# A fused adaLN, state-space and mixture-of-experts block: ten exponentials of one half are put behind the last gelu, five of the other half behind the step's end

## The chip, the cores and the metric

One core of a Trainium2 chip. The metric is the device time of one execution in microseconds (us); the lower, the better. The kernel is written with explicit semaphores: each engine runs its own list of instructions in the order in which they are written, and waits only on semaphores.

## The reference

`x` is 32 sequences of 256 tokens of width 128, fp32. Cut to what matters:

```python
h = layernorm(x) * (1 + ca) + sa
xz = h @ in_proj_w.T + in_proj_b;  xc, z = halves of xz
xs = silu(conv4(xc))
Bm, Cm = xs @ B_w.T + B_b, xs @ C_w.T + C_b            # 32 wide
dt = clip(softplus(xs @ dt_w.T + dt_b), 0.001, 0.2)
for t in 256 tokens:                                   # per sequence, 128 x 32 states
    state = clip(state * exp(dt_t * A) + dt_t * B_t * x_t, -10, 10)
    y_t = C_t . state
o = layernorm(y * silu(z) @ out_w.T + out_b + h) * g + beta
x = x + ga * o
h2 = layernorm(x) * (1 + cb) + sb
moe = top-2 of 8 experts of  gelu(h2 @ Wu[e]) @ Wd[e],  plus a shared expert
x = x + gb * (shared + moe)
```

## The kernel before

**Stages and steps.** The 256 tokens are cut into 16 chunks of 16 tokens (of all 32 sequences). A loop over steps `c` from -2 to 17 works on five stages at once, each for another chunk: `norm` (chunk c+2), `prep` (c+1: projection, convolution, dt, the decays), `scan` (c), `post` (c-1: output projection and second norm) and `ffn` (c-2: nine experts, the shared one is number 0). Each step has 16 places, `k` = 0 to 15, one for each token of the scan. Every engine runs its own `body(c)` over the places, in which `if k == ...` lines place its part of each stage. The order is written out by hand, in `WORK` for TensorE and the one PSUM tile `work`, in `DECAYS_AT`, `EXP_TABLE_AT` and `UP_AT` for the scalar engine.

**Decays.** `decay[128, token, n]` = exp(dt * A[:, n]) is made by the scalar engine, one exponential per `n` (32 of them) and half chunk (8 tokens by 32 sequences, 256 columns). Half 0 serves places 0 to 7 of the next step, half 1 places 8 to 15. An entry `(k, half, lag, n0, n1)` of `DECAYS_AT` says: at place `k` make the exponentials `n0` to `n1` of that half, for the chunk of the next step if `lag` is 1. TensorE turns them into the scan's PSUM tile token by token (`turn_decays(k + 1)` at place k, `turn_decays(0)` of the next chunk at place 15). `turn_decays` of places 0 and 8 first waits for all 32 exponentials of the half:

```python
if k % HT == 0:
    pe.wait_ge(decay_made[k // HT], N * (q + 1))
```

**Experts.** `up(e)` on TensorE (two 512-column products into the two tiles `up_ps`) stands at place `UP_AT[e]` = 1, 2, 3, 6, 7, 8, 11, 12, 13 and waits until gelu `e - 1` has emptied the same tile. The scalar engine's `gelu(e)` stands at the same place. `down<e>` is one to two places later. Gelu, exponential and silu are in different table sets, so the engine reloads a table (`ACT_TABLE_LOAD`) where it changes; `exp_table()` (L522) loads the set of exp and ln by hand at the places of `EXP_TABLE_AT`.

**Around the end of a step.** TensorE at place 14: `add_inputs(14)`, `read_out(13)`, `turn2` (transposes of `h2`), `turn_decays(15)`, `down8`. At place 15: `add_inputs(15)`, `read_out(14)`, `logits`, `turn_decays(0)` of the next chunk, `turn` (transposes of `h`). At place 0: `add_inputs(0)`, `read_out(15)`, `xc`, `turn_decays(1)`. `read_out(0)` at place 1 waits for `y_kept`, the scalar engine's copy of `y_ps`, then come `turn_next`, `turn_decays(2)` and `up(0)`; at place 2 `xc_next`, which waits for the copy of `turn_next`, `turn_decays(3)` and `up(1)`, which waits for gelu 0.

The scalar engine before, from place 8 on: gelu 5, table, half 0's exponentials 0 to 7, 7 to 17 (place 9), 17 to 28 (10), 28 to 32 (11), gelu 6 (11), copy of `dtx0` (12), gelu 7 (12), gelu 8 (13), copy of `turn2` (14), table (15), copy of `turn` (15), half 1's exponentials 0 to 9 (15); then the copies of `xc` and `y_ps` and exponentials 9 to 17 at place 0, 17 to 19 at place 1, gelu 0.

Of the kernel before, what the change touches and what calls it, by code (L numbers as in the profile page):

```python
# [29 lines left out]
NB, L, D, N, K = 32, 256, 128, 32, 4  # L30
F, E, MOD = 256, 8, 6
P = 128
T = 16
# [21 lines left out]

DECAYS_AT = [(15, 1, 1, 0, 9), (0, 1, 0, 9, 17), (1, 1, 0, 17, 19), (5, 1, 0, 19, 26), (6, 1, 0, 26, N),
             (8, 0, 1, 0, 7), (9, 0, 1, 7, 17), (10, 0, 1, 17, 28), (11, 0, 1, 28, N)]
EXP_TABLE_AT = (5, 8, 15)  # L60

# [28 lines left out]
def active(stage, c):  # L92

    return not isinstance(c, int) or 0 <= c - LAG[stage] < CH
# [9 lines left out]
def work_count(name, c):  # L104

    n = 0
    for _, _, stage, use in WORK:
        n += active(stage, c)
        if use == name:
            return work_before(c) + n  # L110
    raise KeyError(name)
# [8 lines left out]
def adaln_block(nc, x, in_w, in_b, conv_w, conv_b, a_log, b_w, b_b, c_w, c_b, dt_w, dt_b, out_w, out_b,  # L120
                ln_g, ln_beta, wg, wu, wd, c_t, wmod, out):
    ctx = ExitStack()
    with ctx:
# [382 lines left out]
        def _(act):  # L506
# [9 lines left out]
            def settle():  # L516

                act.wait_ge(started, 1)

            def exp_table():  # L520

                act.preload_act_table_set("natural_log_exp_and_others")  # L522

            def full(name, c):
                act.wait_ge(work_full, work_count(name, c))

            def decays(half, q, n0, n1):

                if n0 == 0:
                    act.wait_ge(dt_done, q + 1)  # L530
                    if not isinstance(q, int) or q >= 1:
                        act.wait_ge(decay_turned, HALVES * (T * (q - 1) + HT * (half + 1)))
                for n in range(n0, n1):
                    tokens = slice(half * HT * NB, (half + 1) * HT * NB)
                    nc.scalar.activation(decay[:, tokens, n], dt[:, tokens], ACT.Exp, scale=neg_a[:, n:n + 1]).then_inc(decay_made[half], 1)  # L535

            def gelu(e, q):
                for f in range(FT):
                    act.wait_ge(up_done[f], EX * q + e + 1)
                    if f == 0 and (e >= HBUF or not isinstance(q, int) or q >= 1):  # L540

                        old = (e - HBUF, q) if e >= HBUF else (e - HBUF + EX, q - 1)
                        act.wait_ge(work_full, work_count(f"down{old[0]}", old[1] + 2))
                    nc.scalar.activation(hid[:, e % HBUF, f, :], up_ps[f][:, :], ACT.Gelu).then_inc(gelu_done[f], 1)  # L544

            def dtx_half(half, q):

                if not isinstance(q, int) or q >= 1:
                    act.wait_ge(added, HALVES * (T * (q - 1) + HT * (half + 1)))
                nc.scalar.activation(dtx_tok[:, 2 * half:2 * half + 2, :],  # L550
                                     work[:, 0:2 * D].rearrange("p (j d) -> p j d", d=D), ACT.Copy).then_inc(work_read, 1)

            def body(c):
                norm, prep, scan, post, ffn = (active(s, c) for s in STAGES)
                later = not isinstance(c, int)
                for k in range(T):
                    if k == 14 and post:
                        full("turn2", c)
                        nc.scalar.activation(h2_t[:, :], work[:, :], ACT.Copy).then_inc(work_read, 1)
                    if k == 0 and prep:  # L560
                        full("xc", c)
                        if later or c >= 0:
                            act.wait_ge(conv_step, 2 * K * (c + 1))
                        nc.scalar.activation(xc[:, 2 * NB:2 * NB + TOK], work[:, :], ACT.Identity,
                                             bias=in_b_sb[:, 0:1]).then_inc(work_read, 1)
                    if k == 1 and prep:
                        full("turn_next", c)
                        nc.scalar.activation(h_t[:, TOK:], work[:, 0:NB], ACT.Copy).then_inc(work_read, 1)
                    if k == 0 and post:
                        q = c - 1  # L570
                        act.wait_ge(y_done, T * (q + 1))
                        if later or q >= 1:
                            act.wait_ge(work_full, work_count("turn_y", c - 1))
                        nc.scalar.activation(y_tok[:, :, :], y_ps[:, :, :], ACT.Copy).then_inc(y_kept, 1)  # L574
                    if k == 4 and prep:

                        q = c + 1
                        full("z", c)
                        if later or q >= 2:
                            act.wait_ge(work_read, work_count("turn_y", c))  # L580
                        settle()
                        nc.scalar.activation(z_act[:, q % 2, :], work[:, :], ACT.Silu,
                                             bias=in_b_sb[:, 1:2]).then_inc(work_read, 1)
                    if k == 12 and prep:
                        full("dtx0", c)
                        dtx_half(0, c + 1)

                    if ffn and k in UP_AT and k in EXP_TABLE_AT:
                        gelu(UP_AT.index(k), c - 2)
                    if k in EXP_TABLE_AT and (prep or k == T - 1 and (norm or post)):  # L590
                        exp_table()
                    if k == 15 and norm:
                        full("turn", c)
                        nc.scalar.activation(h_t[:, 0:TOK], work[:, :], ACT.Copy).then_inc(work_read, 1)  # L594
                    if k == 1 and ffn:
                        q = c - 2
                        act.wait_ge(gap_done, q + 1)
                        nc.scalar.activation(rt[:, 1, :], rt[:, 0, :], ACT.Exp).then_inc(gap_exp, 1)
                    for at, half, lag, n0, n1 in DECAYS_AT:
                        if at == k and (prep if lag else scan):  # L600
                            decays(half, c + lag, n0, n1)
                    if k == 5 and prep:

                        q = c + 1
                        act.wait_ge(work_read, work_count("dt", c))
                        nc.scalar.activation(dt_raw[:, :], dt_raw[:, :], ACT.Exp).then_inc(dt_exp_done, 1)
                        act.wait_ge(dt_exp_done, q + 1)
                        nc.scalar.activation(dt_raw[:, :], dt_raw[:, :], ACT.Ln, bias=1.0).then_inc(dt_log_done, 1)
                    if ffn and k in UP_AT and k not in EXP_TABLE_AT:
                        gelu(UP_AT.index(k), c - 2)  # L610
                    if k == 2 and scan:
                        full("dtx1", c)
                        dtx_half(1, c)
                    if k == 3 and prep:

                        q = c + 1
                        act.wait_ge(conv_step, 2 * K * q + 2 * K - 1)
                        if later or q >= 1:
                            act.wait_ge(work_full, work_count("c1", c))
                            act.wait_ge(dtx_done, q)  # L620
                        for i in range(P // ROWS):
                            last = nc.scalar.activation(  # L622
                                xs[:, :].rearrange("p (j i s b) -> p i j s b", j=NT, i=P // ROWS, s=SPT)[:, i],
                                cv[:, :].rearrange("p (j s i b) -> p i j s b", j=NT, i=P // ROWS, s=SPT)[:, i],
                                ACT.Silu, bias=conv_b_sb[:, 0:1])
                        last.then_inc(xs_done, 1)

            macros(act, body)

        @block.vector  # L630
# [491 lines left out]
```

## Time and profile before

| | |
|---|---|
| median of 3 runs | 1489.48 us (1487.82 to 1490.13) |
| the profiled execution | 1491.29 us, its span 1489.4 us |
| TensorE busy | 90% of the span, mean granted clock 0.954 |
| VectorE, scalar engine, GpSimd busy | 66%, 63%, 49% |
| one step in the middle | about 87 us |
| chain that ended last | 60% TensorE, 30% scalar engine |

A row of the timeline gives start, duration, engine, line, operation, output and inputs, the number of instructions merged, and in brackets the idle time before them with what ended it. PE is TensorE, ACT the scalar engine, DVE VectorE, POOL GpSimd; PEclk is the granted clock as a share of full speed (1.00 is 2.4 GHz, 0.50 is 1.2 GHz).

### The profile page before, as it was taken

What the parts mean: (1) busy time and instruction counts of PE and PEld (TensorE: products, weight loads), DVE (VectorE), ACT (ScalarE), POOL (GpSimd) and SP (SyncE); (2) the same over time, 40 slices, a digit from 0 to 9 for tenths busy, and PEclk for the clock granted to TensorE, in tenths of its full rate; (3) what the DMA queues carried; (4) which work ended last, traced back from release to release, by engine and by line L of the source; (5) the groups of instructions that cost most, each with busy time, mean ns of one, the idle gap of its engine ahead of it and who ended that gap; (6) DMA issues with size and microseconds to landing.
All of it is one profiled execution on the core that took longest, in us unless ns stands there. A gap on an engine that the chain in (4) does not pass through costs nothing.

```text
span 1489.4 us, 35298 instructions
## 1 busy us (share of the span) xinstructions
PE 1340.8 (90%) x14164; PEld 991.2 (67%) x14164; DVE 981.9 (66%) x2376; ACT 937.2 (63%) x1667; POOL 724.1 (49%) x619
## 2 busy tenths in 40 slices
PE   2388799999999999999999999999999999999987
PEld 0266667677676767767676776767676676777655
DVE  3377867576667757676776767677576667767541
ACT  1885677565767756576675657677565767753331
POOL 2534435636365563636556363645636365532363
PEclk7599999999999999999999999999999999999999
DMA  3000000000000000000000000000000000000000
GB/s 105 15 1 9 10 7 9 16 9 16 1 13 12 9 16 8 15 3 12 13 9 16 9 16 2 16 9 9 16 9 16 2 8 9 9 9 9 8 7 8
DMA packets 31460, 18.46 MB, mean 12 GB/s; under 512 B 4929, under 2 KB 30913, under 8 KB 31041
## 3 DMA queue, kind: packets, MB, share of 16 engines
q1 hardware_dynamic: 30000, 15.58, 3.8%
q8 instruction: 112, 1.84, 0.5%
q10 hardware_dynamic: 1296, 0.63, 0.2%
q14 instruction: 52, 0.42, 0.1%
HBM read 12.00 MB, written 4.19 MB: 11 GB/s over the span
## 4 chain that ended last, share of the span: by engine, by line
PE 60%; ACT 30%; DVE 4%; issue 4%; POOL 1%; DMA 0%; ACTq 0%; POOLq 0%; DVEq 0%
ACT decay L535 22%; PE up_ps L1044 16%; PE work L1031 13%; PE scan_ps L930 10%; PE scan_ps L950 8%; PE y_ps L969 5%; PE work L976 2%; ACT L544 2%; DVE state L729 1%; PE work L1006 1%; ACT hid L544 1%; ACT L522 1%; PE work L1016 1%; ACT L622 1%; PE work L1023 1%
## 5 line engine op out<-in xcount | busy, mean ns | idle before, releaser
L535 ACT ACTIVATE decay<-dt,neg_a 128x256 f32<-128x256 f32 x1024 | 537.8, 713 | 0.6 <-DVE dt L813 0.2
L720 DVE TENSOR_TENSOR scan_ps<-scan_ps,state 128x512 f32<-128x512 f32 x512 | 332.8, 693 | 171.8 <-PE scan_ps L930 169.7
L489 POOL TENSOR_TENSOR acc<-acc,scaled 128x512 f32<-128x512 f32 x128 | 163.3, 1276 | 502.8 <-DVE scaled L744 499.4
L729 DVE TENSOR_SCALAR state<-scan_ps 128x512 f32<-128x512 f32 x512 | 329.8, 686 | 81.4 <-PE scan_ps L950 79.5
L544 ACT ACTIVATE hid<-up_ps 128x512 f32<-128x512 f32 x288 | 167.4, 596 | 340.4 <-PE up_ps L1044 340.0
L1044 PE MATMUL up_ps<-h_t,wu_sb 128*128 128x512 f32 x576 | 295.8, 639 | 37.3 <-ACT hid L544 37.3
L930 PEld LDWEIGHTS scan_ps<-ident,decay 128*128 128x128 f32 x2048 | 244.5, 148 | 109.2 <-issue 59.3
L930 PE MATMUL scan_ps<-ident,decay 128*128 128x128 f32 x2048 | 298.3, 288 | 19.8 <-ACT decay L535 13.3
L1031 PE MATMUL work<-wd_sb,hid 128*128 128x128 f32 x2304 | 284.8, 277 | 4.6 <-DVE scaled L744 3.9
L1031 PEld LDWEIGHTS work<-wd_sb,hid 128*128 128x128 f32 x2304 | 272.4, 193 | 12.2 <-issue 5.5
L950 PE MATMUL scan_ps<-dtx_tok,b_rows 32*128 32x128 f32 x4096 | 232.6, 297 | 20.7 <-DVE scan_ps L720 20.3
L950 PEld LDWEIGHTS scan_ps<-dtx_tok,b_rows 32*128 32x128 f32 x4096 | 181.2, 186 | 90.6 <-DVE scan_ps L720 55.5
L1044 PEld LDWEIGHTS up_ps<-h_t,wu_sb 128*128 128x128 f32 x576 | 104.1, 202 | 127.5 <-issue 73.5
L744 DVE TENSOR_TENSOR scaled<-work,cw 128x512 f32<-128x512 f32 x128 | 88.5, 691 | 138.0 <-PE work L1031 138.0
L969 PE MATMUL y_ps<-state,c_diag 128*32 128x128 f32 x4096 | 166.4, 280 | 13.7 <-ACT y_tok L574 13.7
L969 PEld LDWEIGHTS y_ps<-state,c_diag 128*32 128x32 f32 x4096 | 97.1, 109 | 45.0 <-DVE state L729 16.0
L381 POOL TENSOR_TENSOR b_rows<-b_tok,row_mask 128x1024 f32<-128x1024 f32 x64 | 121.2, 1917 | 4.8 <-PE scan_ps L950 4.8
L522 ACT ACT_TABLE_LOAD x51 | 65.4, 1283 | 6.6 <-DVE gate_beta L676 5.7
L446 POOL TENSOR_TENSOR cv<-cv,scratch 128x512 f32<-128x512 f32 x48 | 61.2, 1274 | 3.8
L594 ACT ACTIVATE h_t<-work 128x512 f32<-128x512 f32 x16 | 9.6, 598 | 79.1 <-PE work L976 79.1
L441 POOL TENSOR_TENSOR scratch<-xc,conv_w_sb 128x512 f32<-128x512 f32 x48 | 50.0, 1042 | 17.3 <-DVE xc L784 15.9
L544 ACT ACT_TABLE_LOAD x43 | 55.2, 1283 | 1.1 <-PE work L1031 0.4
(119 smaller groups left out, 1018.1 us busy)
## 6 DMA issues: line engine op xcount, KB each, us to landing
x_in<-in_x SPq DMA_DIRECT2D x64, 64.0 KB, 2.0
x_res<-in_x SPq DMA_DIRECT2D x64, 64.0 KB, 2.0
out_y<-acc SPq DMA_DIRECT2D x64, 64.0 KB, 1.8
wu_sb<-in_wu SPq DMA_DIRECT2D x1, 1152.0 KB, 7.5
wd_sb<-in_wd SPq DMA_DIRECT2D x1, 1152.0 KB, 9.8
hid<-in_wmod ACTq DMA_DIRECT2D x1, 384.0 KB, 5.0
x_in<-in_x SPq DMA_DIRECT2D x16, 16.0 KB, 1.8
in_w_sb<-in_in_w SPq DMA_DIRECT2D x1, 128.0 KB, 2.3
```

The source lines that it names most:

```text
L381: last = nc.gpsimd.tensor_tensor(b_rows[:, j, :, :], b_tok[:, j, :].unsqueeze(1).broadcast_to([P, ROWS, N]), row_mask[:, :].unsqueeze(2).b ...
L489: nc.gpsimd.tensor_tensor(acc[:, :, :], acc[:, :, :], scaled[:, e % 2, :].rearrange("p (j d) -> p j d", j=NT), ALU.add).then_inc(acc_step, 1)
L535: nc.scalar.activation(decay[:, tokens, n], dt[:, tokens], ACT.Exp, scale=neg_a[:, n:n + 1]).then_inc(decay_made[half], 1)
L544: nc.scalar.activation(hid[:, e % HBUF, f, :], up_ps[f][:, :], ACT.Gelu).then_inc(gelu_done[f], 1)
L720: nc.vector.tensor_tensor(half_of(i), half_of(i), rows_of_state(k + 1, i), ALU.mult).then_inc(decayed, 1)
L729: nc.vector.tensor_scalar(rows_of_state(k, i), half_of(i), -CLIP, CLIP, ALU.max, ALU.min).then_inc(state_done, 1)
L744: nc.vector.tensor_tensor(scaled[:, e % 2, :].rearrange("p (j d) -> p j d", d=D), work[:, :].rearrange("p (j d) -> p j d", d=D), cw[:, :, ...
L930: last = nc.tensor.matmul(scan_ps[:, g // 2, g % 2 * D:(g % 2 + 1) * D], decay[:, at:at + BQ, :].rearrange("p b n -> p (b n)"), ident[:, : ...
L950: last = nc.tensor.matmul(scan_ps[:, g // 2, g % 2 * D:(g % 2 + 1) * D], b_rows[strip, j, at:at + BQ, :].rearrange("p b n -> p (b n)"), dt ...
L969: last = nc.tensor.matmul(y_ps[rows(tile), k // SPT, :], blocks[:, at:at + NB], state[:, k % 2, g * D:(g + 1) * D], start=(place == 0), st ...
L1031: last = nc.tensor.matmul(work[:, j * D:(j + 1) * D], hid[:, e % HBUF, f, j * P:(j + 1) * P], wd_sb[:, e, f, :], start=(f == 0), stop=(f = ...
L1044: nc.tensor.matmul(up_ps[f][:, :], wu_sb[:, e, f * P:(f + 1) * P], h2_t[:, :], start=True, stop=True)\
```

## The change

Ten exponentials of half 0 (22 to 32) move from places 10 and 11 to place 14, so gelu 6 has 22 instead of 32 exponentials ahead of it, and the ten come behind gelu 8 and the copy of `turn2`. The hand-written table load of place 15 moves to place 14, between that copy and the ten. Of half 1, the exponentials 4 to 9 move from place 15 to place 0, behind the copies of `xc` and `y_ps`, which so stand between exponential 4 and the next 13. No instruction is added or removed. DMAs, TensorE, VectorE and GpSimd keep their lists.

```diff
-DECAYS_AT = [(15, 1, 1, 0, 9), (0, 1, 0, 9, 17), (1, 1, 0, 17, 19), (5, 1, 0, 19, 26), (6, 1, 0, 26, N),
-             (8, 0, 1, 0, 7), (9, 0, 1, 7, 17), (10, 0, 1, 17, 28), (11, 0, 1, 28, N)]
-EXP_TABLE_AT = (5, 8, 15)
+DECAYS_AT = [(15, 1, 1, 0, 4), (0, 1, 0, 4, 17), (1, 1, 0, 17, 19), (5, 1, 0, 19, 26), (6, 1, 0, 26, N),
+             (8, 0, 1, 0, 7), (9, 0, 1, 7, 17), (10, 0, 1, 17, 22), (14, 0, 1, 22, N)]
+EXP_TABLE_AT = (5, 8, 14)
...
-                    if k in EXP_TABLE_AT and (prep or k == T - 1 and (norm or post)):
+                    if k in EXP_TABLE_AT and (prep or k == T - 2 and (norm or post)):
                         exp_table()
```

## Rows read from the trace of the kernel before

**Rows 1.** Waits of TensorE, 240 to 1310 us: total us, times, longest
```profile
PE up_ps L1044 <- ACT hid L544: 34.4, 19, 2.2
```

**Rows 2.** Timeline of the scalar engine, one step, places 8 to 13
```profile
590.80 16.42 ACT L535 ACTIVATE decay<-dt,neg_a 128x256 f32<-128x256 f32 x32
607.25 1.28 ACT L544 ACT_TABLE_LOAD   x1
608.54 1.08 ACT L544 ACTIVATE hid<-up_ps 128x512 f32<-128x512 f32 x2
```

**Rows 3.** Timeline of TensorE, same step, places 11 to 13
```profile
603.00 1.88 PE L1044 MATMUL up_ps<-h_t,wu_sb 128*128 128x512 f32 x4
...
609.19 2.41 PE L1044 MATMUL up_ps<-h_t,wu_sb 128*128 128x512 f32 x4 [2.22 <-ACT hid L544]
...
616.67 1.98 PE L1044 MATMUL up_ps<-h_t,wu_sb 128*128 128x512 f32 x4
```

**Rows 4.** Timeline of TensorE, places 12 and 13, the step at 783
```profile
783.25 1.98 PE L1044 MATMUL up_ps<-h_t,wu_sb 128*128 128x512 f32 x4 [2.21 <-ACT hid L544]
...
789.06 1.98 PE L1044 MATMUL up_ps<-h_t,wu_sb 128*128 128x512 f32 x4
```

**Rows 5.** Busy us of each engine, then granted clock, behind the stall at place 12
```profile
261.20:266.20 5.00, 4.96 (x18) 3.46 (x19) 1.30 (x2) 1.95 (x4) 1.36 (x2) 0.66 0.02 3
...
783.20:788.20 5.00, 4.96 (x40) 3.83 (x44) 1.57 (x3) 1.95 (x4) 1.36 (x2) 1.00 0.02 3
...
1303.60:1308.60 5.00, 4.91 (x18) 2.90 (x19) 0.86 (x2) 2.00 (x5) 1.38 (x2) 0.67 0.00 0
```

**Rows 6.** Timeline of TensorE, places 14 to 2
```profile
622.49 0.66 PE L976 MATMUL work<-ident,h 128*128 128x128 f32 x4
...
627.98 1.07 PE L930 MATMUL scan_ps<-ident,decay 128*128 128x128 f32 x8
...
631.22 1.12 PE L999 MATMUL work<-h_t,in_w_sb 128*128 128x512 f32 x2
...
635.85 0.65 PE L969 MATMUL y_ps<-state,c_diag 128*32 128x128 f32 x16 [0.97 <-ACT y_tok L574]
...
643.07 1.98 PE L1044 MATMUL up_ps<-h_t,wu_sb 128*128 128x512 f32 x4 [1.03 <-ACT hid L544]
```

**Rows 7.** Timeline of the scalar engine, places 14 to 1
```profile
623.18 0.60 ACT L559 ACTIVATE h_t<-work 128x512 f32<-128x512 f32 x1 [3.89 <-PE work L976]
623.80 1.28 ACT L522 ACT_TABLE_LOAD   x1
629.52 0.60 ACT L594 ACTIVATE h_t<-work 128x512 f32<-128x512 f32 x1 [4.43 <-PE work L976]
630.01 4.77 ACT L535 ACTIVATE decay<-dt,neg_a 128x256 f32<-128x256 f32 x9
634.57 0.66 ACT L564 ACTIVATE xc<-work,in_b_sb 128x512 f32<-128x512 f32 x1
```

**Rows 8.** Timeline of TensorE, places 15 to 2, one step later, with a slow stretch
```profile
714.80 1.07 PE L930 MATMUL scan_ps<-ident,decay 128*128 128x128 f32 x8
...
730.36 1.88 PE L1044 MATMUL up_ps<-h_t,wu_sb 128*128 128x512 f32 x4
```

**Rows 9.** Busy us and granted clock behind `read_out(0)`, steps 2 and 15
```profile
200.70:206.00 5.30, 5.29 (x36) 3.41 (x39) 2.40 (x15) 5.28 (x13) 5.07 (x5) 0.68 0.01 3
...
1329.00:1334.30 5.30, 5.29 (x53) 3.49 (x54) 4.38 (x19) 5.02 (x10) 1.03 (x1) 1.00 0.00 0
```

**Rows 10.** Timeline of the scalar engine, ends of steps -1 and 1
```profile
63.63 0.42 ACT L550 ACTIVATE dtx_tok<-work 128x256 f32<-128x256 f32 x1
...
188.84 1.28 ACT L522 ACT_TABLE_LOAD   x1
```

**Rows 11.** Timeline of TensorE, ends of steps -1 and 1
```profile
63.90 1.97 PE L930 MATMUL scan_ps<-ident,decay 128*128 128x128 f32 x8 [13.31 <-ACT decay L535]
...
192.85 1.07 PE L930 MATMUL scan_ps<-ident,decay 128*128 128x128 f32 x8
```

## The prediction

> **What bounds the kernel now.** I read the page first, then the waits of TensorE, the chain of waits over three steps, the timelines of TensorE and the scalar engine side by side over one step, and last the granted clock stretch by stretch. TensorE is busy 90% of the span, so in the middle of the kernel a step (about 87 us) is TensorE's own list plus the places where it stops. There are two kinds of stop that matter, both for a gelu [rows 1]: 19 waits of 34.4 us in all. Thirteen of them are the stop at place 12, once in each of steps 2 to 14: `up(7)` waits for gelu 6, 2.22 us in the step shown [rows 3]; the other six stand before `up(1)`, 1.03 us each [rows 6].
>
> The stop at place 12 comes from the scalar engine. It makes 32 exponentials in one piece from 590.80, 16.42 us, loads gelu's table at 607.25 and starts gelu 6 at 608.54 [rows 2]; TensorE had made gelu 6's input with the `up(6)` of 603.00 and resumes at 609.19 [rows 3].
>
> The idle time is not the whole cost. Behind it the granted clock falls to its lower level, 1.2 GHz: 12 of the 13 stretches of 5 us behind this stop have a mean clock of 0.66 to 0.76, one (the step at 783) has 1.00 [rows 5]. From `up(7)` to `up(8)` TensorE needs 616.67 - 609.19 = 7.48 us with the clock down [rows 3] and 789.06 - 783.25 = 5.81 us without [rows 4]: 1.67 us more.
>
> The second region is the step's end. From `turn_decays(0)` to `up(1)` it is 643.07 - 627.98 = 15.09 us [rows 6]. The scalar engine is then busy without a gap: copy of `turn` at 629.52, nine exponentials of 4.77 us, copy of `xc` at 634.57 and so on to gelu 0 [rows 7], and TensorE waits 0.97 us at `read_out(0)` and 1.03 us at `up(1)` [rows 6]. In 7 of 14 steps the clock falls there too, as in step 2 and not in step 15 [rows 9]; the same way is then 730.36 - 714.80 = 15.56 us [rows 8]. The mean is 15.33 us.
>
> **Part 1: ten exponentials fewer ahead of gelu 6.** One exponential in a train costs (16.42 - 4.77) / (32 - 9) = 0.507 us [rows 2, 7], and the last of a train 0.71 us to its end. Gelu 6 could start 5.07 us earlier. It is then held by `up(6)`, whose first half is done at about 604.0 [rows 3]; with the table load of 1.28 us still behind that (the worst order) gelu 6's first half ends at 605.9, and TensorE wants it at 609.19 - 2.22 = 606.97. So the whole stop goes, with at least 1 us to spare. Gain for a step: 2.20 us idle, and 1.67 us of slow clock in 12 of 13 steps, 1.54 us; 3.74 us together.
>
> **Part 2: the ten exponentials behind the copy of `turn2`.** The moved table load was hidden in 4.43 us of idle time between the copies of `turn2` and `turn` [rows 7]. Now it and the ten stand between `turn2` and the 32nd exponential, for which `turn_decays(0)` waits. From the start of `turn2`: the copy starts 623.18 - 622.49 = 0.69 us later and the table 0.62 us after that, the table takes 1.28 us, the ten 9 x 0.507 + 0.71 = 5.27 us, the signal 0.05 us: 7.91 us [rows 6, 7]. TensorE arrives after 627.98 - 622.49 = 5.49 us [rows 6]. New stop: 2.42 us. Behind the waiting `turn_decays(0)` on TensorE's list stand `turn`, `add_inputs(0)`, `read_out(15)` and `xc`; the scalar engine waits for `turn` and for `xc`, VectorE for the decays and for the scan's sums. Nothing can pass it.
>
> Of the table load: the rows show 1.28 us, and the instruction behind it starts 0.01 us after its end [rows 2]. The Trainium skill, page "ScalarE: Activation LUTs", section "What ACT_TABLE_LOAD costs", puts about 1.38 us of drain on top for every switch, 2.66 us in all. By that price the new stop would be 3.8 us instead of 2.4, and 13 steps would come to some 18 us more; the trace has no such gap before or behind a load, so I don't count it.
>
> **Part 3: half 1's exponentials behind the copies.** From `turn_decays(0)` on the scalar engine has the same work up to gelu 0, only in another order (4 and 13 in place of 9 and 8), so gelu 0 doesn't come earlier. The copy of `y_ps` comes up to five exponentials, 2.5 us, earlier, so TensorE's 0.97 us at `read_out(0)` go; but that time is then waited for before `xc_next` and `up(1)`, since gelu 0 ends the chain either way. One thing is worse: after only four exponentials (3 x 0.507 + 0.71 = 2.23 us) the scalar engine can take `xc` at 4.05 us after `turn_decays(0)`, and TensorE's `xc` ends at 631.22 + 1.12 - 627.98 = 4.36 us [rows 6, 7], so it waits and everything behind it slips by 0.36 us. To `up(1)`: 15.09 + 0.36 = 15.45 us at full clock.
>
> **Part 4: the clock behind the new stop.** The trace has no stop there. The nearest row is the stop at place 12, 2.2 us long, behind which the clock fell 12 times of 13 [rows 5]; a stop of 2.42 us right behind `logits` should do the same. One such fall costs TensorE 1.67 us. On the way to `xc` some of it lies in gaps in which TensorE waits for VectorE anyway: I take 1.1 us of delay for the scalar engine's chain, between 0 (fall entirely hidden) and 1.7 us. So to `up(1)` it is 16.55 us, 1.22 us over the mean of before. TensorE meanwhile waits about 2 us before `xc_next` and `up(1)`, in one region instead of two pieces 7 us apart, so the clock may fall once more there, now right on TensorE's path behind gelu 0: bounds 0 and 1.67 us, I take half, 0.85 us (half is what the shorter waits of before did, 7 of 14 [rows 9]).
>
> **The sum.** For each of steps 2 to 14: +2.42 + 1.22 + 0.85 - 3.74 = +0.75 us, times 13 = +9.8 us.
> The ends: in step -1 the copy of `dtx0`, 0.42 us [rows 10], and the table load, 1.28 us [rows 7], now come ahead of the last ten exponentials, on which `turn_decays(0)` waits anyway (13.31 us) [rows 11]: +1.7 us. Step 0's `turn_decays(0)` has no `turn2` ahead of it: nothing there, and -1 us for the wait at `read_out(0)` of step 1, where no gelu 0 takes it back. Step 1 has `turn2` but no gelu 6 to gain from: the ten end at 188.84 + 1.28 + 5.27 = 195.39 [rows 10], TensorE was there at 192.85 [rows 11], +2.6 us, and with the slip +3.2. Together +3.9 us. The last two steps keep their order.
> In all +13.7 us. The profiled execution's own 1491.29 us would become 1505; it stands 1.8 us above the median of the three runs, so against the median: 1503 us.
>
> **Rivals.** What a measurement of this kernel can tell from no change is 0.2%, 3 us.
> (a) Forecast: the new stop brings the clock down and half the saved time or more goes into gelu 0's chain. 1495 to 1518 us, chance 0.6.
> (b) The clock falls at both stops every time, and the slow stretch behind `turn_decays(0)` isn't absorbed: per step 2.42 + (15.45 + 1.7 - 15.33) + 1.67 - 3.74 = +2.17 us, 13 times, and 3.9: 1521 us (1518 to 1526). Chance 0.08. For it: the stop ends before only little work; against it: VectorE's gaps on that way.
> (c) The slow clock is wholly hidden behind `turn_decays(0)` and does half its harm at `up(1)`: 2.42 + 0.12 + 0.85 - 3.74 = -0.35 us, 13 times, and 3.9: -0.7 us, 1489 us. The same. Chance 0.12.
> (d) The other side: the clock holds at both new stops. Then a step is 2.42 + 0.12 - 3.74 = -1.20 us, 13 times -15.6, with the ends -12 us: 1478 us. Its place is `turn_decays(0)`; it decides as soon as the two falls together cost under 0.7 us a step. For it: behind the stop at 783 the clock stayed at 1.00; against it: it fell behind the 12 others, all shorter than the new one [rows 5]. Chance 0.16, with all mixtures of it and (c) that end under 1486.5.
> (e) The stop at `up(7)` doesn't go, because something behind the exponentials (`up(6)`, the table) holds gelu 6: then the gain of 3.74 us is gone, up to +45 us, 1535 us. The rows leave 1 us of slack, so 0.04.
>
> **How the numbers follow.** The likeliest is (a), 1503 us. The range of 8 in 10 reaches down through (c) to the edge of (d) and up to the edge of (b): 1484 to 1518. Faster by over 0.2%: (d), 0.16, and a little of (c): 0.18. Within 0.2%: the most of (c) and the low end of (a): 0.13. Slower: the rest, 0.69.
>
> **What would show it.** In the new profile: the wait of `up_ps` for `hid` at place 12 gone, in all 13 steps, with the clock there at 1.00. A new wait of `scan_ps` (L930) for `decay` of 2.4 us, 14 times (13 and step 1). Clock rows near 0.66 behind it. The wait of `y_ps` for `y_tok` gone, that of `up_ps` for `hid` at `up(1)` grown from 1 to about 1.5 us, and a new one of 0.4 to 0.7 us at `xc_next` (L1001). The scalar engine idle some 0.4 us or more before the copy of `xc`. The prediction is wrong if the clock behind the new stop stays at 1.00, or if its fall doesn't reach gelu 0, or if the scalar engine has the ten ready in less than 7.9 us after `turn2`.

## The result and the profile after

| | before | after |
|---|---|---|
| median | 1489.81 us | 1509.91 us (1506.48 to 1511.9) |
| ratio, 95% interval | | 1.0135 (1.0114 to 1.0157) |
| profiled execution, its span | 1491.29, 1489.4 us | 1509.18, 1507.3 us |
| mean granted clock | 0.954 | 0.961 |

The two mean clocks can't be set side by side as they stand: the record of the new profile begins only at 69 us. For the time before, it has 1.00, though TensorE works at half speed there in both kernels (the first product with `in_w_sb` takes 2.08 us in both, 1.12 us at full clock). Where both records are whole, the new kernel has the lower clock, down for 118 us instead of 87. The first of these rows is of before, 30 to 50 us, then the same of after, then the rest of before and of after (busy us of PE, PEld, DVE, ACT, POOL; then PEclk, share of DMA, GB/s):

```profile
30.00:50.00 20.00, 8.85 (x26) 3.78 (x25) 3.66 (x15) 10.17 (x17) 11.31 (x11) 0.50 0.00 0
30.00:50.00 20.00, 8.87 (x26) 3.78 (x25) 3.66 (x15) 10.17 (x17) 11.29 (x11) 1.00 0.00 0
70.00:1489.40 1419.40, 1320.41 (x14091) 980.21 (x14091) 961.85 (x2297) 903.42 (x1609) 695.46 (x586) 0.97 0.04 10
70.00:1507.30 1437.30, 1321.63 (x14100) 986.35 (x14099) 964.49 (x2299) 913.47 (x1613) 695.26 (x586) 0.96 0.04 10
```

The change costs 20 us, where 13.7 us were forecast. First the waits of TensorE in the new kernel from 240 to 1310 us, in which 12 steps end (total us, times, longest); they answer to [rows 1]:

```profile
PE scan_ps L930 <- ACT decay L535: 27.3, 12, 2.3
PE up_ps L1044 <- ACT hid L544: 21.2, 12, 1.8
PE work L1001 <- ACT h_t L568: 7.7, 12, 0.7
```

The stops at place 12 are gone: the 12 waits for a gelu that are left are all those before `up(1)`, now 1.77 us each. The stop before `turn_decays(0)` is there, 2.3 us long (3.1 us at the end of step 1). The timeline of the scalar engine over one step shows the new order; it answers to [rows 2, 7]:

```profile
600.97 11.38 ACT L535 ACTIVATE decay<-dt,neg_a 128x256 f32<-128x256 f32 x22
612.36 1.28 ACT L544 ACT_TABLE_LOAD   x1
614.23 0.60 ACT L544 ACTIVATE hid<-up_ps 128x512 f32<-128x512 f32 x1 [0.58 <-PE up_ps L1044]
...
629.20 0.60 ACT L559 ACTIVATE h_t<-work 128x512 f32<-128x512 f32 x1 [3.89 <-PE work L976]
629.82 1.28 ACT L522 ACT_TABLE_LOAD   x1
631.11 5.25 ACT L535 ACTIVATE decay<-dt,neg_a 128x256 f32<-128x256 f32 x10
639.26 0.60 ACT L594 ACTIVATE h_t<-work 128x512 f32<-128x512 f32 x1 [2.91 <-PE work L976]
639.76 2.25 ACT L535 ACTIVATE decay<-dt,neg_a 128x256 f32<-128x256 f32 x4
642.92 0.69 ACT L564 ACTIVATE xc<-work,in_b_sb 128x512 f32<-128x512 f32 x1 [0.92 <-PE work L999]
643.51 0.59 ACT L574 ACTIVATE y_tok<-y_ps 128x512 f32<-128x512 f32 x1
643.98 6.79 ACT L535 ACTIVATE decay<-dt,neg_a 128x256 f32<-128x256 f32 x13
```

TensorE in the same step; it answers to [rows 6]:

```profile
628.51 0.66 PE L976 MATMUL work<-ident,h 128*128 128x128 f32 x4
...
636.41 1.97 PE L930 MATMUL scan_ps<-ident,decay 128*128 128x128 f32 x8 [2.27 <-ACT decay L535]
638.17 1.06 PE L976 MATMUL work<-ident,h 128*128 128x128 f32 x4
...
641.35 1.53 PE L999 MATMUL work<-h_t,in_w_sb 128*128 128x512 f32 x2
...
650.85 0.41 PE L1001 MATMUL work<-h_t,in_w_sb 128*128 128x32 f32 x2 [0.65 <-ACT h_t L568]
651.09 1.07 PE L930 MATMUL scan_ps<-ident,decay 128*128 128x128 f32 x8
653.93 1.98 PE L1044 MATMUL up_ps<-h_t,wu_sb 128*128 128x512 f32 x4 [1.77 <-ACT hid L544]
```

From `turn2` to `turn_decays(0)` it is 7.90 us (before 5.49). `turn_decays(0)` itself takes 1.97 us instead of 1.07, since the clock is down; `xc` ends late, and the scalar engine, which has only four exponentials to make, stands 0.92 us before its copy. From there to gelu 0 it is busy without a gap, so that delay arrives at `up(1)`. The clock in the same stretches (busy us of PE, PEld, DVE, ACT, POOL; then PEclk, share of DMA, GB/s):

```profile
633.00:636.40 3.40, 1.14 (x16) 0.97 (x8) 1.07 (x3) 3.36 (x7) 3.24 (x3) 0.85 0.00 0
636.40:640.00 3.60, 3.59 (x28) 3.26 (x28) 1.40 (x2) 0.73 (x2) 3.46 (x4) 0.50 0.30 73
640.00:643.00 3.00, 3.00 (x29) 1.63 (x26) 1.29 (x2) 2.08 (x5) 1.61 (x1) 0.63 0.00 0
643.00:651.00 8.00, 7.00 (x86) 4.75 (x85) 6.41 (x21) 8.00 (x18) 5.63 (x5) 1.00 0.01 2
```

It falls at all 14 new stops, at most 3 us before their end or 0.5 us behind it; in the rows here about 1 us before (0.85 over the first 3.4 us). In 7 of them, this one too, it stays down about twice as long as in the others.

Set side by side over the 13 steps from `turn_decays(0)` at the end of step 1 to that of step 14 (from the timelines of TensorE, means in us):

| | turn2 to turn_decays(0) | to up(1) | to the next turn2 | step |
|---|---|---|---|---|
| before | 5.49 | 15.33 | 66.07 | 86.89 |
| after | 7.90 | 16.86 | 62.45 | 87.21 |

So in the middle the gain of 3.6 us and the loss of 3.9 us all but cancel: 13 x 0.32 = 4.2 us. The rest of the loss is at the ends. `turn_decays(0)` of step 1 starts at 201.49 instead of 192.85 us (+8.6), and from that of step 14 (1335.17, before 1322.40) to the end of the span it is 172.1 instead of 167.0 us (+5.1). 4.2 + 8.6 + 5.1 = 17.9 us, the difference of the spans.

The 8.6 us of the start come in pieces: 1.7 up to the first `turn_decays(0)`, 1.2 in step 0, 2.5 from the `turn_decays(0)` at its end to `turn_decays(4)` of step 1, 0.7 from there on, and 2.5 at the stop at the end of step 1. In the third piece the wait at `read_out(0)` is gone, but one of 1.60 us stands before `xc_next`. The clock falls in it for 6.8 us; before, it fell at `read_out(0)` for 3.4. Up to `turn_decays(0)` of step 1 the clock falls 6 times, for 30 us in all, instead of 4 times for 14 us (without the slow start that both have). TensorE in step 1, before and then after:

```profile
132.58 0.97 PE L969 MATMUL y_ps<-state,c_diag 128*32 128x128 f32 x16 [0.96 <-ACT y_tok L574]
137.68 0.41 PE L1001 MATMUL work<-h_t,in_w_sb 128*128 128x32 f32 x2
```
```profile
140.83 0.63 PE L1001 MATMUL work<-h_t,in_w_sb 128*128 128x32 f32 x2 [1.60 <-ACT h_t L568]
141.27 1.95 PE L930 MATMUL scan_ps<-ident,decay 128*128 128x128 f32 x8
```

The start differs from trace to trace: with the same instructions up to there, this `turn_decays(0)` starts at 202.96 us in e4, 202.06 in e5, 204.89 in e6 and 204.27 in e12, so 8.6 us is the low end of 8.6 to 12.0. In the order of before it is 192.85 and, in e9, 194.22.

At the end of step 14 there is no `turn` (no chunk is left to load), so before the nine exponentials came right behind the table, under TensorE's own work; now `turn_decays(0)` waits for ten of the 14 that stand there, and 13 instead of 8 are made between the copy of `y_ps` and gelu 0. `turn_decays(0)` to `up(1)` is 15.36 us there instead of 11.85, and the clock falls once more, 27 us behind it. Both parts of the change have a share in these 5.1 us: the same stretch is 169.1 us with the ten alone (e1) and 170.5 us with half 1's order alone (e2). Scalar engine, end of step 14, before and after:

```profile
1319.53 4.81 ACT L535 ACTIVATE decay<-dt,neg_a 128x256 f32<-128x256 f32 x9
1325.78 0.60 ACT L574 ACTIVATE y_tok<-y_ps 128x512 f32<-128x512 f32 x1 [1.45 <-PE y_ps L969]
1326.28 4.26 ACT L535 ACTIVATE decay<-dt,neg_a 128x256 f32<-128x256 f32 x8
```
```profile
1329.85 7.29 ACT L535 ACTIVATE decay<-dt,neg_a 128x256 f32<-128x256 f32 x14
1340.23 0.60 ACT L574 ACTIVATE y_tok<-y_ps 128x512 f32<-128x512 f32 x1 [3.09 <-PE y_ps L969]
1340.72 6.75 ACT L535 ACTIVATE decay<-dt,neg_a 128x256 f32<-128x256 f32 x13
```

### The profile page after: what moved, and what is told of

Its sections match the earlier page's. It is cut to its first block, busy times and chain, and to the rows that moved or that the text cites. A ratio compares the mean times of both kernels' runs of the same rounds, so it can differ in the third digit from the quotient of the medians.

```text
span 1507.3 us, 35298 instructions
## 1 busy us (share of the span) xinstructions
PE 1340.4 (89%) x14164; PEld 996.1 (66%) x14164; DVE 983.4 (65%) x2376; ACT 945.7 (63%) x1667; POOL 723.9 (48%) x619
## 4 chain that ended last, share of the span: by engine, by line
PE 69%; ACT 23%; DVE 4%; issue 3%; POOL 1%; DMA 0%; ACTq 0%; DVEq 0%; POOLq 0%
PE up_ps L1044 16%; PE work L1031 16%; ACT decay L535 15%; PE scan_ps L930 13%; PE scan_ps L950 10%; PE y_ps L969 6%; PE work L976 3%; DVE state L729 2%; ACT L522 1%; ACT L544 1%; PE work L1006 1%; PE work L1016 1%; ACT L622 1%; PE work L1009 1%; ACT hid L544 1%
## 5 line engine op out<-in xcount | busy, mean ns | idle before, releaser
L1044 PE MATMUL up_ps<-h_t,wu_sb 128*128 128x512 f32 x576 | 281.4, 613 | 26.8 <-ACT hid L544 26.8
L1044 PEld LDWEIGHTS up_ps<-h_t,wu_sb 128*128 128x128 f32 x576 | 99.4, 193 | 110.6 <-issue 71.0
L969 PE MATMUL y_ps<-state,c_diag 128*32 128x128 f32 x4096 | 169.9, 285 | 0.0
L372 POOL TENSOR_TENSOR rstd<-ve,minus_half 128x4 f32<-128x4 f32 (+1 forms) x48 | 51.4, 1070 | 3.7
```

The costliest lines, as they stand in the source:

```text
L969: last = nc.tensor.matmul(y_ps[rows(tile), k // SPT, :], blocks[:, at:at + NB], state[:, k % 2, g * D:(g + 1) * D], start=(place == 0), st ...
L1044: nc.tensor.matmul(up_ps[f][:, :], wu_sb[:, e, f * P:(f + 1) * P], h2_t[:, :], start=True, stop=True)\
```

## The experiments

The first four were made to part the new stop from the new order of the copies. Theory: the stop and the slow clock behind it. Rival: the copies between 4 and 13.

**e1, the ten exponentials alone.**

```diff
-DECAYS_AT = [(15, 1, 1, 0, 4), (0, 1, 0, 4, 17), ...
+DECAYS_AT = [(15, 1, 1, 0, 9), (0, 1, 0, 9, 17), ...
```

> The changed kernel with half 1's exponentials back at 9 and 8: only the ten exponentials and the table load are at place 14. Theory (the stop before turn_decays(0) and the slow clock behind it cost the time): the stop stays at 2.3 us, 12 or more times, the clock falls behind it, and only the scalar engine's wait for xc (0.4 to 0.9 us a step) goes, 13 times: 1500 us (1496 to 1506). Rival (the copies of xc and y between 4 and 13 are what costs): the loss goes with them, 1485 to 1493 us.

Measured: 1486.8 us, ratio to before 0.9971 (0.9955 to 0.9987). That misses the theory's range and lies in the rival's, 23 us below the whole change. The stop is as long and the clock falls at all 14 of them, but little of it arrives. Timeline of TensorE, then of the scalar engine, in e1:

```profile
455.13 1.09 PE L930 MATMUL scan_ps<-ident,decay 128*128 128x128 f32 x8 [2.28 <-ACT decay L535]
...
459.34 2.08 PE L999 MATMUL work<-h_t,in_w_sb 128*128 128x512 f32 x2
...
470.58 1.88 PE L1044 MATMUL up_ps<-h_t,wu_sb 128*128 128x512 f32 x4
```
```profile
457.45 4.74 ACT L535 ACTIVATE decay<-dt,neg_a 128x256 f32<-128x256 f32 x9
462.00 0.64 ACT L564 ACTIVATE xc<-work,in_b_sb 128x512 f32<-128x512 f32 x1
```

TensorE's `xc` ends at 461.42, as late as the slow clock makes it, and the scalar engine comes for it at 462.00 without a wait. To `up(1)` it is 15.45 us here and 15.79 in the mean (after: 16.86). The five exponentials ahead of the copies were the reserve that took up the slow clock. Of the 24.5 us between the two profiled spans, 14 come on the way to `up(1)` (13 x 1.08 us), 4 behind it (the clock falls there in none of the 13 steps instead of 2) and 6.6 at the ends.

**e2, half 1's order alone.**

```diff
-DECAYS_AT = [(15, 1, 1, 0, 9), (0, 1, 0, 9, 17), ...      # kernel before
+DECAYS_AT = [(15, 1, 1, 0, 4), (0, 1, 0, 4, 17), ...
```

> The kernel before with half 1's exponentials at 4 and 13 alone. Theory: the wait of y_ps for y_tok goes, the same time is waited for before xc_next and up(1), and the scalar engine waits about 0.3 us for xc: within 0.3% of before, 1487 to 1495 us, point 1492. Rival (this part costs the loss): 1505 us or more.

Measured: 1522.5 us, ratio 1.0221 (1.0186 to 1.0257), 13 us more than the whole change. The rival's price, but not by delay: to `up(1)` it is 15.42 us in the mean, hardly more than before. What is new stands behind `up(1)`. TensorE in e2, then the clock there:

```profile
651.28 0.41 PE L1001 MATMUL work<-h_t,in_w_sb 128*128 128x32 f32 x2 [0.60 <-ACT h_t L568]
651.53 1.07 PE L930 MATMUL scan_ps<-ident,decay 128*128 128x128 f32 x8
654.37 3.60 PE L1044 MATMUL up_ps<-h_t,wu_sb 128*128 128x512 f32 x4 [1.77 <-ACT hid L544]
```
```profile
640.00:654.30 14.30, 11.63 (x134) 8.08 (x131) 10.27 (x28) 13.65 (x27) 13.69 (x12) 1.00 0.08 19
654.40:658.00 3.60, 3.60 (x6) 1.51 (x6) 0.00 (x0) 1.00 (x2) 0.75 (x2) 0.55 0.00 0
```

The wait of 0.97 us at `read_out(0)` and that of 1.03 us at `up(1)` [rows 6] have become one of 0.60 us before `xc_next` and one of 1.77 us before `up(1)`, with 1.3 us of work between them. The clock falls behind them in 12 of the 13 steps, besides the fall behind place 12. A step is 88.67 us, 1.8 more than before.

**e3, five exponentials in place of ten.**

```diff
-             (8, 0, 1, 0, 7), (9, 0, 1, 7, 17), (10, 0, 1, 17, 22), (14, 0, 1, 22, N)]      # e1
+             (8, 0, 1, 0, 7), (9, 0, 1, 7, 17), (10, 0, 1, 17, 27), (14, 0, 1, 27, N)]
```

> As e1, but five exponentials instead of ten are put behind the copy of turn2 (22 to 27 stay at place 10). Theory: gelu 6 still comes in time (27 exponentials end at 604.7 in the time of the step shown, gelu 6 at 606.6, wanted at 606.97), so the gain of 3.9 us a step stays; the five are ready 2.5 us earlier than the ten, which is more than the stop of 2.4 us: no stop, no fall of the clock. 13 x 3.9 = 51 us less, 4 us more at the ends: 1443 us (1435 to 1452). Rival (the exponentials behind turn2 aren't what costs, but the table load there or the order): no faster than 1480 us.

Measured: 1442.6 us, ratio 0.9674 (0.9644 to 0.9703), as the theory has it. `turn2` to `turn_decays(0)` is 5.49 us as before, place 12 has no stop, a step is 82.86 us. This bears out both sides: what is gained at place 12, and that the ten exponentials are what stops `turn_decays(0)`. The table load at place 14 costs nothing.

**e4, work in the new stop, too much.**

```diff
+                    if k == T - 1 and ffn and prep and post:              # changed kernel, ahead of turn_decays(0)
+                        pe.wait_ge(gelu_done[0], EX * (c - 1))
+                        for _ in range(5):
+                            last = nc.tensor.matmul(up_ps[0][:, :], ident[:, :], h2_t[:, :], start=True, stop=True)
+                        last.then_inc(filled, 1)
```

> The changed kernel with five products of 512 columns of TensorE (2.25 us, results unused) ahead of turn_decays(0) in steps 2 to 14, so that TensorE works in the new stop, which stays as long. Theory (some 1.5 us of each step's loss is the slow clock that the stop brings, not the stop): granted clock 1.00 around the end of these steps, 13 x 1.5 = 20 us less, 1490 us (1486 to 1494). Rival (the clock's fall is hidden in other waits, only the stop itself costs): 1508 to 1512 us.

Measured: 1525.3 us, ratio 1.0221 (1.0185 to 1.0257). The experiment missed its aim: a product of 512 fp32 columns is two instructions, so the five take 4.54 us and `turn_decays(0)` comes 2 us later in each step; the clock fell behind `up(1)` instead in 10 of the steps. It says one thing: where the clock is up, `turn_decays(0)` to `up(1)` takes 663.19 - 647.81 = 15.38 us.

**e5, the same with two products (1.8 us).**

```diff
-                        for _ in range(5):
+                        for _ in range(2):
```

> As e4, but with two products of 512 columns instead of five (four instructions, 1.8 us, since each product is two instructions of 0.45 us), so that they end before the ten exponentials and turn_decays(0) isn't later than in the changed kernel; results unused. Theory (the clock's fall behind the new stop costs 1.5 us a step): from turn_decays(0) to up(1) 15.4 us instead of 16.9 in the mean; but the waits at xc_next and up(1) stay, 2.4 us in all, and the clock may fall there instead: 1490 us if it doesn't, up to 1512 if it falls in every step. Rival (the stop's fall of the clock is hidden): 16.9 us as before.

Measured: 1489.0 us, ratio to before 0.9995 (0.9976 to 1.0015): 21 us less than the changed kernel, with `turn_decays(0)` no earlier. TensorE, then the clock, in e5:

```profile
629.02 1.96 PE L1067 MATMUL up_ps<-h_t,ident 128*128 128x512 f32 x4
631.45 1.09 PE L931 MATMUL scan_ps<-ident,decay 128*128 128x128 f32 x8 [0.47 <-ACT decay L536]
...
646.88 1.98 PE L1045 MATMUL up_ps<-h_t,wu_sb 128*128 128x512 f32 x4 [1.77 <-ACT hid L545]
```
```profile
629.00:634.00 5.00, 4.53 (x34) 3.01 (x33) 1.75 (x4) 3.38 (x7) 4.70 (x5) 1.00 0.16 39
634.00:640.00 6.00, 5.65 (x72) 4.17 (x71) 4.33 (x12) 5.89 (x12) 5.92 (x5) 1.00 0.05 14
```

Behind the filled stops, those of steps 2 to 14, it is 15.43 us to `up(1)` instead of 16.86, and over these steps the clock falls once, behind `up(1)`. So 1.4 us of each step's loss in the changed kernel is the clock that falls at the stop.

**e6, both waits filled.**

```diff
+                    if ffn and prep and k == 2:                           # e5, ahead of up(1)
+                        for _ in range(7):
+                            nc.tensor.matmul(y_ps[:, NT - 1, :], ident[:, :], h2_t[:, 0:D], start=False, stop=True, ...)
```

> e5 with a second filler, 14 instructions of 128 columns (about 1.6 us, results unused) between turn_decays(3) and up(1), where TensorE waits 1.77 us for gelu 0. All waits of the changed kernel stay as long as they are, but TensorE works in them. Theory (of the changed kernel's loss, all of what the clock does is in these two places): no falls in the steps 2 to 14; a step is 7.9 + 15.4 + 50.6 + 11.5 = 85.5 us, 1487 us (1484 to 1492). Rival (the clock doesn't matter): 1510 us.

Measured: 1489.8 us, ratio 0.9997 (0.9984 to 1.0010). A step is 85.60 us and no fall is left between 210 and 1330 us, but e5 had nearly got there without the second filler; it adds nothing.

**e7, e2 with the second filler.** The same lines as in e6, in e2.

> e2 (the kernel before with half 1 at 4 and 13 alone, 1522.5 us) with the filler between turn_decays(3) and up(1). Theory (e2 is slow because its two waits of 1 us each have become one region of 2.4 us at xc_next and up(1), behind which the clock falls in every step): these falls go, up(1) to up(7) is 52.9 us again instead of 54.6, 13 x 1.7 = 22 us less, 1500 us (1495 to 1504), or less if the falls behind place 12 change too. Rival (the later copies of xc and turn_next cost it, by delay): 1520 us or more.

Measured: 1500.5 us, ratio 1.0076 (1.0046 to 1.0106), 22 us less than e2; `up(1)` to `up(7)` is 52.98 us instead of 54.6. `up(1)` comes no earlier than in e2, TensorE only works while it waits: what e2 loses behind `up(1)` is the clock behind its gathered wait. A step is 86.95 us here, as before (86.89). Of the 9.0 us that its profile still has over that of before, 8.2 are at the ends: 4.6 us up to `turn_decays(0)` of step 1 and 3.6 us from that of step 14 on.

**e8, five exponentials and half 1's new order.**

```diff
-DECAYS_AT = [(15, 1, 1, 0, 9), (0, 1, 0, 9, 17), ...      # e3
+DECAYS_AT = [(15, 1, 1, 0, 4), (0, 1, 0, 4, 17), ...
```

> e3 (1442.6 us) with half 1 at 4 and 13. It asks what the change's second part costs where there is no other stop. Theory: the waits of 1 us each become one region of 2.4 us, the slip of 0.36 us comes on top, and the clock falls behind up(1) in some steps or in all: 13 x 0.1 to 13 x 2.0 us more, 1444 to 1470 us, point 1460. Rival (part 3 is harmless once gelu 6 is in time): 1443 us.

Measured: 1464.9 us, ratio 0.9831 (0.9805 to 0.9856), 22 us more than e3, with no stop before `turn_decays(0)` in steps 2 to 14. The clock falls behind `up(1)` in 7 of the 13 steps (`up(1)` to `up(7)` is 52.0 to 52.3 us in those, 50.6 to 50.9 in the others), and `turn_decays(0)` to `up(1)` is 15.42 us from step 2 on, against 15.23.

**e9 and e12, where in the kernel the loss is.** e9 has the change in steps 2 to 13 alone, e12 in all others.

```diff
...
+def new_order(c):
+    return 2 <= c <= 13                      # e12: not 2 <= c <= 13
+def decays_at(k, c):
+    table = DECAYS_AT if new_order(c - 1 if k == 0 else c) else DECAYS_OLD
+    return [u for u in table if u[0] == k]
+def exp_table_at(k, c):
+    return k in (5, 8) or k == (14 if new_order(c) else 15)
...
```

> The change in steps 2 to 13 alone; steps -1 to 1 and 14 and later keep the order of before. Theory (of the changed kernel's 19 us over before, 8.6 us come about ahead of turn_decays(0) at the end of step 1 and 5.1 us behind the one at the end of step 14, only some 4 us in the 13 steps between): the 13.7 us of the ends go, and step 14 loses its gain of 3.9 us against a stop of 2.4 us: 1495 us (1490 to 1500). Rival (the middle costs it, as in the prediction): 1505 us or more.

> The complement of e9: the change in steps -1 to 1 and from 14 on, the order of before in steps 2 to 13. Theory: 8.6 us up to turn_decays(0) of step 1 and 5.1 us behind step 14 are lost by these steps alone; step 14 gains 3.9 us at place 12 and stops 2.4 us at its end: 1490 + 8.6 - 3.9 + 2.4 + 5.1 = 1502 us (1497 to 1506). Rival (the ends cost what the prediction said, 3.9 us): 1492 us or less.

Measured: e9 1495.3 us, ratio 1.0031 (1.0016 to 1.0046); e12 1506.0 us, ratio 1.0086 (1.0057 to 1.0114). Most of the loss is at the ends. e12 lies at the upper edge of its range, 4 us over the point. By its profile, most of that is the start: `turn_decays(0)` of step 1 comes at 204.27 us, 2.8 us later than in the changed kernel with the same instructions. The 13 steps between are 86.85 us each (before 86.89), and the end takes 170.8 us.

**e10, five behind `turn2`, four out of the chain to gelu 0.**

```diff
-DECAYS_AT = [(15, 1, 1, 0, 9), (0, 1, 0, 9, 17), (1, 1, 0, 17, 19), (5, 1, 0, 19, 26), (6, 1, 0, 26, N),    # e3
+DECAYS_AT = [(15, 1, 1, 0, 7), (0, 1, 0, 7, 15), (5, 1, 0, 15, 22), (6, 1, 0, 22, N),
```

> e3 (five exponentials behind turn2) with four of half 1's exponentials moved out of the chain from turn to gelu 0: 7 at place 15, 8 at place 0, none at place 1, 15 to 22 at place 5, 22 to 32 at place 6. The 2.0 us that TensorE waits at read_out(0) and up(1) go, since y_tok is copied 1.0 us and gelu 0 done 2.0 us earlier; gelu 3 at place 6 is 2.0 us later and up(4) at place 7 had 2.7 us to spare. 13 x 2.0 = 26 us less than e3, 1415 us (1408 to 1422). Rival (gelu 3 or half 1's last exponential becomes the new stop): 1435 us or more.

Measured: 1414.3 us, ratio 0.9494 (0.9466 to 0.9521): 5.1% faster than the kernel before, the fastest here. `turn_decays(0)` to `up(1)` is 12.93 us, a step 80.68. What TensorE still waits for from 240 to 1260 us, the three largest:

```profile
PE scan_ps L930 <- DVE state L729: 5.1, 26, 0.2
PE scan_ps L950 <- DVE scan_ps L720: 5.1, 14, 0.4
PE work L1006 <- ACT z_act L582: 4.0, 12, 0.3
```

No wait for a gelu is left, and from 200 to 1330 us the clock never falls.

**e11, eight exponentials.** As e3 with `(10, 0, 1, 17, 24), (14, 0, 1, 24, N)`.

> As e1 and e3, with eight exponentials behind the copy of turn2. The stop before turn_decays(0) is then 2.4 - 1.0 = 1.4 us. If the clock holds behind so short a stop: 13 x (3.9 - 1.4) = 32 us less than before, 7 us more at the ends, 1465 us. If it falls each time as in e1: 1480 us. Theory: it falls in some steps (before, it fell in 7 of 14 behind two waits of 1 us): 1472 us (1464 to 1482).

Measured: 1473.8 us, ratio 0.9891 (0.9867 to 0.9915). The stop is 1.3 us (15.3 us in 12), the clock falls at 9 of the 13 stops of steps 2 to 14, and to `up(1)` it takes between 15.09 and 16.88 us, 16.0 in the mean.

## Why the prediction came out as it did

The direction was right, the new stop, the moved wait and the clock's fall at the stop came where they were forecast, and the point was 7 us low. Two terms of the sum were mis-sized by more than that, in opposite directions: the second fall of the clock and the ends.

**Part 1** (forecast gain 3.74 us a step, measured 3.6, or 3.9 without the two steps in which the clock falls behind `up(1)`): right. Gelu 6's table was loaded 0.58 us before its input was there, and `up(7)` didn't wait at all.

**Part 2** (stop of 2.42 us; measured 2.41): right. That a switch of tables is 1.28 us and no more held too: the copy of `turn2`, the table and the ten follow each other within 0.02 us in the rows after. From the 2.66 us of the Trainium skill's page "ScalarE: Activation LUTs", section "What ACT_TABLE_LOAD costs", the estimate for this stop was 3.8 us; `turn_decays(0)` came 2.41 us later than before.

**Part 3** was right in its parts for steps 2 to 14 and wrong in its weight. The wait is moved and not saved, there is a slip at the copy of `xc`, and gelu 0 isn't earlier: all are in the rows. But it was priced at 0.36 us a step, and e1 against the change puts it at 23 us in all, ends included. It takes away the five exponentials that stood between TensorE's late `xc` and the scalar engine's need of it. With them, e1 hides most of the slow clock (15.79 us to `up(1)`); without them 1.4 us of it arrive (16.86, against 15.43 with the clock up in e5).

**Part 4**: the fall at the new stop was priced at 1.1 us of delay a step and is 16.86 - 15.43 = 1.4 us (13 steps: 4 us more); the second fall, at `up(1)`, was priced at 0.85 us a step and came in 2 of 13 steps, 0.25 us (13 steps: 8 us less). In e2 and e8 it came in 12 and 7 of 13 steps behind waits of the same length. Why so differently isn't settled: that the waits bring it is shown by e7; how often they do was taken as half, and can't be told from the length of the waits.

**The ends**, priced at +3.9 us, are +13.7, the largest miss. (Cut as in the table above, with the 2.07 us from `turn_decays(0)` of step 14 to `up(1)` counted to the end and the slip of step 1 to the middle, the forecast for them is 5.4 us.) "The last two steps keep their order" is one sentence that failed: the order at the end of step 14 does change, and since step 14 has no `turn` to wait for, the moved exponentials lengthen the scalar engine's chain to gelu 0 there, 5.1 us up to the end. The other is the "-1 us for the wait at `read_out(0)` of step 1, where no gelu 0 takes it back": the wait comes back before `xc_next`, 1.60 us long, and brings the clock down, so the start of step 1 costs 2.5 us. Up to `turn_decays(0)` of step 1 it is +8.6 us where 1.7 - 1 + 2.6 = 3.3 were forecast; the forecast had only stops there, and no clock. e9 and e12 agree with the ends as the place, and with their size within the 3.4 us by which the start varies.

Of the rivals, (a) is what happened. (c), the slow clock hidden, is what e1 does, and (e) didn't occur.

## What to carry to other kernels

A move that looks free can take away another one's reserve: work that an engine still has to do while the engine that feeds it is late is what hides the delay. So price a reordering with the other one in place, not alone. When work is moved off one stop onto another engine's idle time, move only as much as the old stop needs (five, not ten: 1442.6 against 1486.8 us) and count the time to the next hard wait. Two waits of 1 us pushed together can cost more than apart, by what the clock does behind them; and the first and last passes of a pipelined loop, where a stage is missing, need a sum of their own.

## What the runs showed of the hardware

TensorE's clock fell to 1.2 GHz at stops of 2.3 us (14 of 14, the first of 3.1 us; in e1 too), of 2.2 us (place 12: before 12 of 13, e2 13 of 13, e7 10 of 13) and of 1.3 us (e11, 9 of 13), and behind two waits of 0.6 and 1.8 us with 1.3 us of work between them (e2, 12 of 13; e8, 7; changed kernel, 2). So the length of a stop alone doesn't tell whether it falls. It stayed at 2.4 GHz when useless products filled all but 0.5 us of the same stops (e5, all 13 filled stops). Such a filler, 1.8 us of matrix work without a result, saved 21 us of a kernel of 1510 us. What a fall costs depends on what waits for TensorE: 1.4 us on the way to `up(1)` in the changed kernel, about 0.7 us in e1 (15.79 against the 15.09 at full clock of [rows 6]). A mean granted clock over the whole span can mislead: here one of two records lacked the slow start, and 0.961 against 0.954 stood for more slow time, 118 us against 87 us from 70 us on.
